# GpSimd's queue in a two-image pipeline: the root of one image's variance moved behind the fourth low-half subtraction

## The chip, the cores and the metric

The program runs on one NeuronCore of a Trainium2 chip. The metric is the device time of one execution in microseconds (us); several executions are timed and their median is given. Five engines have queues of their own and meet only through semaphores: TensorE (PE, its weight loads shown as PEld), VectorE (DVE), ScalarE (ACT), GpSimd (POOL) and SyncE (SP, which issues the DMAs).

## The reference, cut to what matters

The input is 16 images of 256 channels by 32 x 32 pixels. Two blocks follow each other, each on a group-normalised input and each added to its input:

```
x = x + L0_conv(gn(x))      # 1x1 conv, 3 rounds of softmax/mean (EM attention, 32 bases), relu, 1x1 conv, batch norm
x = x + L1_conv(gn(x))      # non-local block: g, theta, phi 1x1 convs, (theta phi / N) g, 1x1 conv, batch norm

def gn(v, G=32, eps=1e-05):               # over groups of 8 channels
    m, s = mean(v), var(v)
    return (v - m) / sqrt(s + eps)
```

The change concerns the second `gn`: its 1/sqrt(variance + eps) for one image, and beside it the split of the first `gn`'s output into halves.

## The kernel before, in words

Images are worked on in 8 pairs; an image is 2 tiles of 128 channels by 1024 pixels, so a pair is 4 tiles (k = 0 to 3). Matrix products take fp32 operands as two fp16 halves: the high half is a rounded copy that ScalarE makes, the low half the difference of value and high half. GpSimd makes the low halves of the normalised tiles: `xl` for the first norm (L428, shown as `x_l<-xs,x_h`, four a pair) and `x1l` for the second (L410, `x_l<-x,x_h`, two an image).

The program is a software pipeline of slots t = -1 to 9, unrolled; `slots` (L288) lists which stages run in each. In slot t the queues carry, interleaved by hand: the first norm of pair t+1 (flag `gn`), the attention rounds of pair t (`em`), the second conv and second norm of pair t-1 (`cv`), whose images are called a = 2t-2 (the older) and b = 2t-1, and the last block of images finished earlier (`lp`, `lq`). Each engine executes its own list strictly in the order written. Flags `cv` and `gn` are both set in slots t = 1 to 6; in slot 1 `lp` is not yet set.

The second norm of image a goes round four engines. TensorE averages over groups (`average_x1`, L1393). VectorE's `group_x1` takes the average out of PSUM (`gm`, L838), squares it (`gsq`, L823), subtracts (`gv`, L825) and adds eps (`gv`, L827, the step called "veps"). GpSimd's `root_x1` raises that to the power -1/2 (`rstd`, L404, 128x2). VectorE's `affine_x1` makes the scale (`gscale`, L860, a tensor_scalar on 128x2 fp32) and shift (`mshift` L861, `gshift` L863). ScalarE then normalises in place (L529) and makes the high halves (`x_h`, L537), one tile after the other; GpSimd makes their low halves (L410); TensorE's `phi_g` (first matmul at L1419) begins with the high halves and ends with the low ones (L1232).

VectorE's list between `group_x1(a)` and `affine_x1(a, 0)` in slots 1 to 6 holds `square_u` (`u` L927 twice, `usq` L930) and two `add_x` (L989), which free a PSUM bank for the last `conv2` product of image b. Later, still in VectorE's order, come `add_mean` (`bias`, L1036, a tensor_tensor of two 128x2 fp32 operands) and the first softmax of the next pair (`soft_shift`, L881).

GpSimd's list in such a slot, before: the low halves of an earlier image (if `lp`), the root of the next pair's first norm (L420, 128x4), `xl` of tiles 0, 1, 2, the root of image a (L404), `xl` of tile 3, the two low halves of image a (L410), the root of image b (L404). The low half of tile 3 is waited for by the fourth DMA transpose of the low halves (`turn_x` on SP, L326) and by the end of the next pair's first logits (`round_logits(g, 0)` on TensorE, L1261 on).

Of the kernel before, what the change touches and what calls it, by code (L numbers as in the profile page):

```python
# [40 lines left out]
PC = PAIR * CT  # L41
# [58 lines left out]
def build(nc, x_dram, pack_dram, out_dram):  # L100
    B = x_dram.shape[0]
    with ExitStack() as ctx:  # L102
# [185 lines left out]
        def slots(slot):  # L288

            pairs = B // PAIR
            slot(-1, em=False, cv=False, lp=False, lq=False, gn=True)
            slot(0, em=True, cv=False, lp=False, lq=False, gn=True)
            slot(1, em=True, cv=True, lp=False, lq=False, gn=True)
            slot(2, em=True, cv=True, lp=True, lq=False, gn=True)
            for t in range(3, pairs - 1):
                slot(t, em=True, cv=True, lp=True, lq=True, gn=True)  # L300
            slot(pairs - 1, em=True, cv=True, lp=True, lq=True, gn=False)
            slot(pairs, em=False, cv=True, lp=True, lq=True, gn=False)
            slot(pairs + 1, em=False, cv=False, lp=True, lq=True, gn=False)
# [86 lines left out]
        @block.gpsimd  # L390
        def _(pool):
            nc.gpsimd.memset(ones16[:, :], 1.0).then_inc(pool_w.sem, 1)
            nc.gpsimd.memset(sixteens[:, :], S_XN).then_inc(pool_w.sem, 1)
            nc.gpsimd.memset(quarters[:, :], S_XN / 64).then_inc(pool_w.sem, 1)
            nc.gpsimd.memset(ones32[:, :], 1.0).then_inc(pool_w.sem, 1)
            nc.gpsimd.memset(minus_half[:, :], -0.5).then_inc(pool_w.sem, 1)
            nc.gpsimd.memset(tiny[:, :], TINY).then_inc(pool_w.sem, 1)
            nc.gpsimd.memset(ident2[:, :, :], 0.0).then_inc(pool_w.sem, 1)
            pool.wait_ge(*pool_w(0, "minus_half"))

            def root_x1(c):

                pool.wait_ge(*vec_gn2(c, "veps"))
                nc.gpsimd.tensor_tensor(rstd2[:, :], gv2[:, :], minus_half[:, 0:CT], ALU.pow).then_inc(pool_gn2.sem, 1)  # L404

            def x1_lo(c, i):

                for ct in range(CT):
                    pool.wait_ge(*act_gn2(c, f"x1h{ct}"))
                    nc.gpsimd.tensor_tensor(x1l[:, i, ct, :], x1[:, i, ct, :], x1h[:, i, ct, :],  # L410
                                            ALU.subtract).then_inc(pool_gn2.sem, 1)

            def slot(t, em, cv, lp, lq, gn):
                a, b, p, q, g = t * PAIR - 2, t * PAIR - 1, t * PAIR - 3, t * PAIR - 5, t + 1
                if lp:
                    x1_lo(p, 1)
                if gn:

                    pool.wait_ge(*vec_gn1(g, "veps"))
                    nc.gpsimd.tensor_tensor(rstd1[:, :], gv1[:, :], minus_half[:, :], ALU.pow).then_inc(pool_gn1.sem, 1)  # L420
                    for k in range(PC):
                        if cv and k == PC - 1:
                            root_x1(a)

                        pool.wait_ge(*act_xh(g, f"xh{k}"))

                        n = N if em else FIRST
                        nc.gpsimd.tensor_tensor(xl[:, k, 0:n], xs[:, k, 0:n], xh[:, k, 0:n],  # L428
                                                ALU.subtract).then_inc(pool_gn1.sem, 1)
                if cv:  # L430
                    if not gn:
                        root_x1(a)
                    x1_lo(a, 0)
                    root_x1(b)

            slots(slot)

        @block.scalar
# [1240 lines left out]
```

## Time and profile before

| | us |
|---|---|
| three runs, median (lowest to highest) | 666.9 (666.64 to 668.42) |
| profiled execution, its own time | 667.26 |
| span of the profiled execution | 665.5 |
| PE busy | 536.5 (81%) |
| DVE busy | 511.6 (77%) |
| ACT busy | 372.5 (56%) |
| POOL busy | 158.2 (24%), of it L428 69.0 and L410 68.9 |

The busy times are unions over an engine's instructions, as shares of the span. A row of a timeline gives the start, the duration (of a run of equal instructions together, with their count at the end), the engine, the line, the operation, what it writes and reads, and in brackets the idle time of the engine before it with what ended it. Starts count from the beginning of the span. The stage of interest returns once a slot, so what one slot gains or loses is multiplied by the number of slots in which it happens.

### The profile page before, as it was taken

Reading aid. Unit: us, or ns where it says so; the run is one execution under the profiler, and the core shown is the slowest. Engines: PE = TensorE matmul, PEld = TensorE weight load, DVE = VectorE, ACT = ScalarE, POOL = GpSimd, SP = SyncE. Lnnn points to the kernel's source line nnn. Section 1 sums busy time; section 2 is a strip of 40 time slices with the busy share of each in tenths; the row PEclk is TensorE's granted clock in tenths of the full one; section 3 lists DMA queues with packets and bytes.
Section 4 is the critical chain, followed back from the end, with each engine's and each line's share of the span. In section 5 each row is a group of like instructions: output and inputs, shape, how many; then the busy total and the mean of one; then the engine's idle time right before and its main releaser. Section 6 shows DMA issues by size and latency. Waiting matters only on the chain. (4 is left out here: it accounts for less than half of the span.)

```text
span 665.5 us, 19373 instructions
## 1 busy us (share of the span) xinstructions
PE 536.5 (81%) x8202; PEld 381.2 (57%) x8202; DVE 511.6 (77%) x1369; ACT 372.5 (56%) x564; POOL 158.2 (24%) x99
## 2 busy tenths in 40 slices
PE   0254557687999799989998998989998999889876
PEld 0153545366576567656765666666765667545543
DVE  5657758868978887888789788978788878867642
ACT  4414726562777467764786378646865423555352
POOL 1500500160205220431134021602052200320220
PEclk9996658698999999999999899999999899999899
DMA  6660190175018800791059303960086004211022
GB/s 263 108 211 1 27 270 24 65 115 204 2 49 169 261 3 3 199 264 48 2 162 233 116 2 116 170 224 2 15 224 146 2 2 160 65 64 64 0 96 96
DMA packets 81270, 70.63 MB, mean 106 GB/s; under 512 B 68640, under 2 KB 68640, under 8 KB 81056
## 3 DMA queue, kind: packets, MB, share of 16 engines
q1 hardware_dynamic: 81184, 69.39, 38.2%
q8 instruction: 65, 1.06, 0.7%
q14 instruction: 21, 0.17, 0.1%
HBM read 35.83 MB, written 16.78 MB: 79 GB/s over the span
## 5 line engine op out<-in xcount | busy, mean ns | idle before, releaser
L410 POOL TENSOR_TENSOR x_l<-x,x_h 128x1024 f16<-128x1024 f32 x32 | 68.9, 2154 | 88.7 <-ACT x_h L537 87.4
L428 POOL TENSOR_TENSOR x_l<-xs,x_h 128x1024 f16<-128x1024 f32 (+1 forms) x32 | 69.0, 2169 | 77.1 <-ACT x_h L524 77.1
L529 ACT ACTIVATE x<-x,gshift,gscale 128x1024 f32<-128x1024 f32 x32 | 39.5, 1235 | 53.7 <-DVE gshift L863 53.7
L997 DVE SCALAR_TENSOR_TENSOR pg_l<-ps,pg_h 128x512 f16<-128x512 f32 x64 | 43.6, 682 | 29.3 <-ACT pg_h L477 29.3
L477 ACT ACTIVATE pg_h<-ps 128x512 f16<-128x512 f32 x64 | 37.6, 596 | 47.0 <-PE ps L1232 47.0
L1226 PE MATMUL ps<-wpg_h,x_h 128*128 128x256 f16 x256 | 60.4, 276 | 0.0
L1226 PE MATMUL ps<-wpg_l,x_h 128*128 128x256 f16 x256 | 60.3, 276 | 0.0
L1226 PE MATMUL ps<-x_h,a_h 128*128 128x512 f16 x128 | 48.9, 382 | 6.0 <-DVE a_h L1020 5.9
L404 POOL TENSOR_TENSOR rstd<-gv,minus_half 128x2 f32<-128x2 f32 x16 | 11.1, 696 | 166.7 <-DVE gv L827 166.7
L1226 PE MATMUL ps<-mp_h,x_h 128*128 128x32 f16 x768 | 42.2, 179 | 10.2 <-ACT x_h L524 8.9
L1226 PEld LDWEIGHTS ps<-mp_h,x_h 128*128 128x128 f16 x768 | 40.6, 97 | 15.3 <-ACT x_h L524 9.0
L1226 PE MATMUL ps<-rec_h,w2t_h 128*128 128x512 f16 x128 | 48.9, 382 | 0.4 <-DVE x L989 0.2
L1226 PE MATMUL ps<-rec_h,w2t_l 128*128 128x512 f16 x128 | 49.1, 384 | 0.0
L1226 PE MATMUL ps<-x_l,a_h 128*128 128x512 f16 x128 | 48.9, 382 | 0.0
L446 ACT ACTIVATE rec_h<-ps 128x512 f16<-128x512 f32 x64 | 35.6, 592 | 16.4 <-PE ps L1369 16.4
L989 DVE SCALAR_TENSOR_TENSOR x<-ps,xres 128x512 f32<-128x512 f32 x64 | 43.2, 684 | 1.9 <-PE ps L1232 1.5
L420 POOL TENSOR_TENSOR rstd<-gv,minus_half 128x4 f32<-128x4 f32 x8 | 8.1, 1008 | 152.6 <-DVE gv L827 152.6
L516 ACT ACTIVATE xs<-image,gshift,gscale 128x1024 f32<-128x1024 f32 (+1 forms) x32 | 37.3, 1192 | 10.9 <-DVE gshift L851 10.6
L1232 PE MATMUL ps<-wpg_h,x_l 128*128 128x256 f16 x256 | 38.9, 275 | 5.5 <-POOL x_l L410 5.5
L1293 PE MATMUL ps<-zz,xt_h 128*128 128x32 f16 x1536 | 43.1, 180 | 0.0
L487 ACT ACTIVATE ob<-ps,bias 128x512 f32<-128x512 f32 x32 | 21.9, 685 | 37.3 <-PE ps L1232 21.4
L978 DVE SCALAR_TENSOR_TENSOR rec_l<-ps,rec_h 128x512 f16<-128x512 f32 x64 | 42.1, 681 | 0.5 <-ACT rec_h L446 0.5
(228 smaller groups left out, 1518.3 us busy)
## 6 DMA issues: line engine op xcount, KB each, us to landing
image<-x_dram SPq DMA_DIRECT2D x16, 1024.0 KB, 7.2
xres<-x_dram SPq DMA_DIRECT2D x16, 1024.0 KB, 7.7
out_dram<-pack SPq DMA_DIRECT2D x16, 512.0 KB, 6.5
out_dram<-ob SPq DMA_DIRECT2D x16, 512.0 KB, 6.6
pack<-pack_dram SPq DMA_DIRECT2D x1, 1280.0 KB, 11.7
pack<-pack_dram SPq DMA_DIRECT2D x1, 939.0 KB, 4.7
xt_h<-x_h SPq DMA_TRANSPOSE x32, 4.1
xt_l<-x_l SPq DMA_TRANSPOSE x32, 3.4
```

Source lines behind the costliest of these rows:

```text
L410: nc.gpsimd.tensor_tensor(x1l[:, i, ct, :], x1[:, i, ct, :], x1h[:, i, ct, :], ALU.subtract).then_inc(pool_gn2.sem, 1)
L428: nc.gpsimd.tensor_tensor(xl[:, k, 0:n], xs[:, k, 0:n], xh[:, k, 0:n], ALU.subtract).then_inc(pool_gn1.sem, 1)
L446: nc.scalar.activation(rh[:, ct, h * HALF:(h + 1) * HALF], ps[:, 4 + j % 2, :], ACT.Relu).then_inc(act_cv.sem, 1)
L477: nc.scalar.activation(ph[:, 2 * j:2 * j + 2, :].rearrange("p t c -> p (t c)"), ps[:, 4 + j % 2, :], ACT.Copy, scale=S_PHI / (S_XN * S_W)) ...
L516: nc.scalar.activation(xs[:, k, 0:n], x[:, k, 0:n], ACT.Identity, bias=gshift1[:, k:k + 1], scale=gscale1[:, k:k + 1]).then_inc(act_gn1.se ...
L529: nc.scalar.activation(x1[:, i, ct, :], x1[:, i, ct, :], ACT.Identity, bias=gshift2[:, ct:ct + 1], scale=gscale2[:, ct:ct + 1]).then_inc(a ...
L978: nc.vector.scalar_tensor_tensor(rl[:, ct, h * HALF:(h + 1) * HALF], ps[:, 4 + j % 2, :], 0.0, rh[:, ct, h * HALF:(h + 1) * HALF], ALU.max ...
L989: nc.vector.scalar_tensor_tensor(x1[:, i, ot, h * HALF:(h + 1) * HALF], ps[:, 2 + j % 2, :], 1.0 / (S_M * S_Z * S_W2), xres[:, CT * i + ot ...
L997: nc.vector.scalar_tensor_tensor(pl[:, 2 * j:2 * j + 2, :].rearrange("p t c -> p (t c)"), ps[:, 4 + j % 2, :], S_PHI / (S_XN * S_W), ph[:, ...
L1226: nc.tensor.matmul(out, p, q, start=start and i == j == 0, stop=False, skip_group_check=True)
L1232: last = nc.tensor.matmul(out, p, q, start=False, stop=i == len(terms) - 1, skip_group_check=True)
L1293: last = nc.tensor.matmul(v_ps[:, ct, i, :], xth[:, CT * i + ct, tile, :], zz[:, i, tile, q, :], start=False, stop=tile == NT - 1 and q == ...
```

## The change

In slots 1 to 6 GpSimd makes all four low halves of the next pair in a row and takes image a's root after them; before, the root stood between the third and the fourth. Slots 7 and 8, which have `cv` without `gn`, keep their order. Nothing is added or removed.

```diff
                     for k in range(PC):
-                        if cv and k == PC - 1:
-                            root_x1(a)
 
                         pool.wait_ge(*act_xh(g, f"xh{k}"))
...
                 if cv:
-                    if not gn:
-                        root_x1(a)
+                    root_x1(a)
                     x1_lo(a, 0)
                     root_x1(b)
```

GpSimd's rows of a slot with both flags, before (`rstd1` and `vec_gn1` belong to the first norm, `rstd2` and `vec_gn2` to the second; `act_xh` and `act_gn2` tell of ScalarE's high halves):

```order
L420 TENSOR_TENSOR rstd1<-gv1,minus_half 128x4 [waits vec_gn1]
L428 TENSOR_TENSOR x_l<-xs,x_h 128x1024 [waits act_xh] x3
L404 TENSOR_TENSOR rstd2<-gv2,minus_half 128x2 [waits vec_gn2]
L428 TENSOR_TENSOR x_l<-xs,x_h 128x1024 [waits act_xh]
L410 TENSOR_TENSOR x1_l<-x1,x1_h 128x1024 [waits act_gn2] x2
L404 TENSOR_TENSOR rstd2<-gv2,minus_half 128x2 [waits vec_gn2]
L410 TENSOR_TENSOR x1_l<-x1,x1_h 128x1024 [waits act_gn2] x2
```

And the same place now (the lines after the edit are two lower at L428 and three lower behind it):

```order
L420 TENSOR_TENSOR rstd1<-gv1,minus_half 128x4 [waits vec_gn1]
L426 TENSOR_TENSOR x_l<-xs,x_h 128x1024 [waits act_xh] x4
L404 TENSOR_TENSOR rstd2<-gv2,minus_half 128x2 [waits vec_gn2]
L410 TENSOR_TENSOR x1_l<-x1,x1_h 128x1024 [waits act_gn2] x2
L404 TENSOR_TENSOR rstd2<-gv2,minus_half 128x2 [waits vec_gn2]
L410 TENSOR_TENSOR x1_l<-x1,x1_h 128x1024 [waits act_gn2] x2
```

The fourth `x_l` has passed the first `rstd2`, in each of the six slots; nothing else moved on GpSimd, and the lists of the other engines hold the same instructions in the same order.

VectorE's rows in slot 1, from the group average of image a to its shift, the same before and now but for the line numbers:

```order
L838 TENSOR_REDUCE gm2<-ps 128x4 [waits pe_gn2]
L823 TENSOR_TENSOR gsq2<-gm2 128x2 [waits vec_gn2]
L825 TENSOR_TENSOR gv2<-gm2,gsq2 128x2 [waits vec_gn2]
L827 TENSOR_SCALAR gv2<-gv2 128x2 [waits vec_gn2]
L927 SCALAR_TENSOR_TENSOR u<-ratio,b1s,ps 128x64 [waits pe_em]
L927 SCALAR_TENSOR_TENSOR u<-ratio,b1s,ps 128x64
L930 TENSOR_TENSOR usq<-u 128x128 [waits vec_em]
L989 SCALAR_TENSOR_TENSOR x1<-ps,xres 128x512 [waits xres_loaded1,pe_cv] x2
L860 TENSOR_SCALAR gscale2<-rstd2 128x2 [waits pool_gn2]
L861 TENSOR_TENSOR mshift2<-gm2,beta0 128x2
L863 SCALAR_TENSOR_TENSOR gshift2<-mshift2,gscale2 128x2 [waits vec_gn2]
```

Nothing moved here; what stands beside these rows on GpSimd did. `gv2` of L827 is what `rstd2` waits for, and `rstd2` (through `pool_gn2`) is what L860 waits for.

## Rows read from the trace of the kernel before

**Rows 1.** Windows of slots 3 and 4: length, busy by engine, granted clock, DMA.
```profile
260.90:331.50 70.60, 64.08 (x1024) 45.94 (x1023) 59.97 (x164) 46.49 (x72) 19.46 (x11) 1.00 0.47 121
331.50:403.20 71.70, 65.17 (x1025) 46.69 (x1023) 60.15 (x164) 46.58 (x72) 19.52 (x12) 0.98 0.44 119
```
**Rows 2.** Timeline of TensorE, slot 2 and, last, slot 1: start, duration, instruction, idle before.
```profile
212.01 0.38 PE L1226 MATMUL ps<-rec_h,w2t_h 128*128 128x512 f16 x1
...
216.79 0.59 PE L1232 MATMUL ps<-x_h,a_l 128*128 128x512 f16 x2
218.37 0.38 PE L1419 MATMUL ps<-brow,sixteens 128*128 128x512 f16 x1 [0.99 <-ACT lnn L468]
...
220.37 0.61 PE L1232 MATMUL ps<-wpg_h,x_l 128*128 128x256 f16 x4 [0.75 <-POOL x_l L410]
...
148.41 0.38 PE L1419 MATMUL ps<-brow,sixteens 128*128 128x512 f16 x1 [2.49 <-ACT lnn L468]
```
**Rows 3.** Timeline of ScalarE, slot 2.
```profile
205.18 1.99 ACT L524 ACTIVATE x_h<-xs 128x1024 f16<-128x1024 f32 x2
...
213.56 1.24 ACT L529 ACTIVATE x<-x,gshift,gscale 128x1024 f32<-128x1024 f32 x1 [2.79 <-DVE gshift L863]
...
217.05 1.06 ACT L537 ACTIVATE x_h<-x 128x1024 f16<-128x1024 f32 x1
```
**Rows 4.** Timeline of GpSimd, slots 0, 1 and 2.
```profile
76.68 6.32 POOL L428 TENSOR_TENSOR x_l<-xs,x_h 128x1024 f16<-128x1024 f32 x3 [0.29 <-ACT x_h L524]
...
133.41 4.23 POOL L428 TENSOR_TENSOR x_l<-xs,x_h 128x1024 f16<-128x1024 f32 x2 [1.50 <-ACT x_h L524]
140.50 0.69 POOL L404 TENSOR_TENSOR rstd<-gv,minus_half 128x2 f32<-128x2 f32 x1 [2.86 <-DVE gv L827]
141.16 2.13 POOL L428 TENSOR_TENSOR x_l<-xs,x_h 128x1024 f16<-128x1024 f32 x1
...
204.22 4.33 POOL L428 TENSOR_TENSOR x_l<-xs,x_h 128x1024 f16<-128x1024 f32 x2 [0.69 <-ACT x_h L524]
210.45 0.70 POOL L404 TENSOR_TENSOR rstd<-gv,minus_half 128x2 f32<-128x2 f32 x1 [1.89 <-DVE gv L827]
211.12 2.13 POOL L428 TENSOR_TENSOR x_l<-xs,x_h 128x1024 f16<-128x1024 f32 x1
215.97 4.34 POOL L410 TENSOR_TENSOR x_l<-x,x_h 128x1024 f16<-128x1024 f32 x2 [2.73 <-ACT x_h L537]
```
**Rows 5.** Timeline of VectorE, slot 2.
```profile
209.81 0.16 DVE L823 TENSOR_TENSOR gsq<-gm 128x2 f32<-128x2 f32 x1
...
210.20 0.17 DVE L827 TENSOR_SCALAR gv<-gv 128x2 f32<-128x2 f32 x1
...
210.99 1.28 DVE L989 SCALAR_TENSOR_TENSOR x<-ps,xres 128x512 f32<-128x512 f32 x2
212.18 1.08 DVE L860 TENSOR_SCALAR gscale<-rstd 128x2 f32<-128x2 f32 x1
...
213.36 0.16 DVE L863 SCALAR_TENSOR_TENSOR gshift<-mshift,gscale 128x2 f32<-128x2 f32 x1
...
216.53 1.58 DVE L1036 TENSOR_TENSOR bias<-bias_a,mres 128x2 f32<-128x2 f32 x1
```
**Rows 6.** Lines L860 and L823 in the whole run: ns min/median/max, starts, forms.
```profile
L860 DVE TENSOR_SCALAR gscale<-rstd x16: 159/169/1086, 142.2 to 636.2; 128x2 f32<-128x2 f32 x16
...
L823 DVE TENSOR_TENSOR gsq<-gm x24: 160/160/163, 15.5 to 634.9; 128x2 f32<-128x2 f32 x16, 128x4 f32<-128x4 f32 x8
```
**Rows 7.** Timeline of VectorE, slot 1, slot 6 and, last, slot 0.
```profile
139.86 0.16 DVE L823 TENSOR_TENSOR gsq<-gm 128x2 f32<-128x2 f32 x1
...
142.23 1.08 DVE L860 TENSOR_SCALAR gscale<-rstd 128x2 f32<-128x2 f32 x1
...
496.73 1.08 DVE L860 TENSOR_SCALAR gscale<-rstd 128x2 f32<-128x2 f32 x1
...
81.39 1.76 DVE L930 TENSOR_TENSOR usq<-u 128x128 f32<-128x128 f32 x1
```

## The prediction

> **What bounds the kernel now.** I read the windows of the slots first, then TensorE's timeline in one slot for its waits, then the queues that end these waits, backwards: ScalarE, GpSimd, VectorE.
>
> The windows say that slots repeat: slot 3 lasts 70.60 us and TensorE is busy for 64.08 us of it [rows 1]. So the kernel is a cycle in which TensorE waits at a few places for the other engines; only what shortens one of those waits, or makes a new one, changes the time. Two of them belong to the second norm of image a. In slot 2 TensorE stands idle 0.99 us ahead of L1419 and 0.75 us ahead of L1232 at 220.37 [rows 2]. The reader is to see whose work ends them. L1419 is the start of `phi_g(a)`, which needs both high halves. The profile names ScalarE's `lnn`, but ScalarE's second `x_h` of L537 ends at 217.05 + 1.06 = 218.11, and TensorE starts at 218.37 after stepping through its semaphore waits [rows 2, 3]. The second wait is for GpSimd's low halves, which start at 215.97 and end at 220.31 [rows 4]. Both hang on one moment: ScalarE starts L529 at 213.56 after 2.79 us of idleness, ended by `gshift`, which VectorE finishes at 213.36 + 0.16 = 213.52 [rows 3, 5].
>
> What makes `gshift` late is two rows above it: `gscale` (L860), two numbers a partition, takes 1.08 us [rows 5], where the median of its 16 is 0.169 us [rows 6]. It ends at 212.18 + 1.08 = 213.26, and GpSimd's fourth `x_l`, which began at 211.12, ends at 213.25 [rows 4, 5]. The pair ends together in slot 1 as well: 143.31 and 143.29 [rows 4, 7]. All six slots with the changed order show it (slot 6 is the last of them [rows 7]). So VectorE's tiny tensor_scalar stands still while GpSimd subtracts. That is the stall which the change can remove: 1.08 - 0.17 = 0.91 us a slot.
>
> **The change, part by part.** One subtraction, 2.13 us, moves ahead of a root, 0.70 us; nothing is added. On GpSimd the fourth `x_l` can start as soon as the third ends, if its high half is there: ScalarE ends the fourth `x_h` at 205.18 + 1.99 = 207.17, the third `x_l` ends at 204.22 + 4.33 = 208.55 [rows 3, 4]. So in slot 2 it runs from 208.55 to 210.68, not from 211.12 to 213.25. In front of the old place GpSimd had waited 1.89 us for "veps" [rows 4], and the subtraction fills that hole. No DMA is issued by the moved step. SP's queue gets the fourth low half 2.57 us earlier and TensorE's first logits do too, but neither waited for it in this slot: the two waits above are TensorE's only ones in the stretch, and the transposes that SP issues ahead of the fourth one are still under way when the low half is made, early or late. I cost that at nothing; what hides it is TensorE's own work from 212.01 to 217.38 [rows 2].
>
> *Slot 1.* There the third `x_l` ends at 133.41 + 4.23 = 137.64, so the fourth would end at 139.77, before `gsq` starts at 139.86 [rows 4, 7]. VectorE's chain to "veps" is untouched, the root starts as before at 140.50, ends at 141.19, and `gscale` at 142.23 meets an idle GpSimd: it ends at 142.40, not at 143.31, a gain of 0.91 us. TensorE's wait ahead of `phi_g` is 2.49 us there [rows 2], so it can take all of it.
>
> *Slots 2 to 6.* Here VectorE is earlier relative to GpSimd: `gsq` starts at 209.81 [rows 5], in the middle of the moved subtraction (208.55 to 210.68). Whether `gsq` then waits is not to be read from `gsq` itself: all 24 of it take 0.160 to 0.163 us [rows 6], none under a subtraction. The nearest rows bound it. From below: no wait at all, 0.16 us. From above: `bias` (L1036), a tensor_tensor of two fp32 operands of 128x2 like `gsq`, takes 1.58 us from 216.53 and ends at 218.11, as the first low half of L410 (215.97 and half of 4.34: 218.14) does [rows 4, 5]. `usq` (L930), a tensor_tensor that multiplies a tile by itself as `gsq` does, took 1.76 us in slot 0 from 81.39 to 83.15, where three subtractions ended at 83.00 [rows 4, 7]. I take the wait: form and operands of `gsq` are those of these two rows. Ended as `gscale` is, within 0.02 us of the subtraction, `gsq` ends at 210.70 instead of 209.97, 0.73 us late.
>
> The Trainium skill, page "SBUF — State Buffer", section "Who interferes with whom", puts it as a lock: a VectorE instruction with two inputs in SBUF contends with a GpSimd instruction that reads SBUF, and the one that comes second is blocked for all of the other's duration. This trace agrees with it at `bias` (1.58 us [rows 5]); no run here yet shows `gsq` itself. By that rule `gsq` waits and the sum is the one below; were it to hold for `gscale` alone, the sum would be that of the first rival.
>
> What is queued behind `gsq` moves with it: "veps", `u`, `usq`, two `add_x`, then `gscale`. "veps" ended at 210.37 [rows 5], now 211.10; the root of 0.70 us then ends near 211.9, still ahead of `gscale`, which starts at 212.18 + 0.73 = 212.91. GpSimd is idle by then, so `gscale` takes 0.17 and ends at 213.08 instead of 213.26. **Net: 0.18 us earlier** in each of five slots; most of the stall has only changed places.
>
> Who waits for the instructions that come 0.73 us late? TensorE's last `conv2` product of image b needs the bank freed by the first of the two `add_x`: that ends at 210.99 + 0.68 = 211.67, then 212.40, and the product starts at 212.01 now [rows 2, 5]. It would start near 212.45, 0.44 us late, and with it all that follows up to 216.79 + 0.59 = 217.38, then 217.82. But TensorE would be released into `phi_g` at 218.37 - 0.18 = 218.19 [rows 2]. The 0.99 us wait covers the 0.44; 0.37 us is left. Were the cover gone altogether, a steady slot would lose 0.44 us instead of gaining 0.18.
>
> **Sum.** 0.91 + 5 x 0.18 = 1.81 us less. The profiled execution took 667.26 us, so 665.45; it stands 0.36 above the median of the three runs, 666.9, from which I predict 666.9 - 1.8 = **665.1 us**. With the ends of the row bounds, a steady slot gains between 0.91 (no wait of `gsq` or "veps") and 0.05 (release 0.15 late, as `usq` shows): -0.91 - 4.55 = -5.5 us and -0.91 - 0.25 = -1.2 us. What a gain after `gshift` is worth further on depends on nothing else being late next: TensorE's next waits in the slot are for GpSimd's low halves, which shift alike.
>
> **Rivals.** *First, no wait of `gsq` (chance 0.08).* Then `gshift` comes 0.91 us earlier in all six slots: 666.9 - 5.5 = 661.4 us. TensorE's waits of 0.99 and 2.49 us [rows 2] would allow it. Against it stand `bias` and `usq`. If `gsq` passes and only "veps" (a tensor_scalar like `gscale`) is held until 210.70, a slot gains 0.91 - 0.33 = 0.58: 663.1 us; I count it here.
>
> *Second, slot 1 gains and the five steady slots nothing (0.15).* Either the release is late as in `usq`, or the 0.18 us goes into a wait elsewhere: 666.9 - 0.9 = 666.0 us.
>
> *Third, the clock turns it into a loss (0.14).* TensorE's granted clock is 1.00 in slot 3 and 0.98 in slot 4: so for a part of slot 4 TensorE had the lower of its two levels, 1.2 and not 2.4 GHz, and the slot lasted 71.70 instead of 70.60 us [rows 1]. Such a fall costs 1.1 us. The change shifts every wait of TensorE by up to 1.8 us by the end and makes a new one of 0.44 us in five slots. Slots 2 and 3 have no fall now; if they get one each, and one more slot does, 3 x 1.1 - 1.8 = +1.5: 668.4 us, slower. It decides from two falls more than now (+0.4 us). For it: a fall can come or go by how waits lie in time. Against it: the sum of TensorE's waits gets smaller, and falls can vanish as well as come.
>
> *Fourth, the root waits behind a late fourth `x_h` (0.05).* The root has 212.91 - 211.9 = 1.0 us to spare and ScalarE is 208.55 - 207.17 = 1.38 us early, so ScalarE would have to be 2.4 us late; beyond this each microsecond costs five: 2 us late past that point would make 677. Nothing in ScalarE's rows points there.
>
> That the change does nothing is excluded: GpSimd's list has the new order in six slots.
>
> **How the numbers follow.** The forecast has the rest, 0.58: 665.1 us. Its own range, one clock fall less or one more, is 664.0 to 666.2. A measurement of this kernel can tell about 0.3% from no change, 2.0 us, so faster means under 664.9 and slower over 668.9. The forecast lies at that edge: of its 0.58 I give 0.26 to faster, 0.32 to same. The first rival adds 0.08 to faster; the second 0.15 to same; of the third, 0.10 is same and 0.04 slower; of the fourth, 0.02 and 0.03. Together 0.34, 0.59, 0.07. The range 663.1 to 667.3 takes in the forecast, the "veps" case, the second rival and a clock with two falls more (667.3), and leaves out the first rival's full gain and the two losses.
>
> **What the changed profile would show.** Right: `gscale` at 0.17 us in slots 1 to 6; `gsq` at 0.16 in slot 1 and near 0.9 us in slots 2 to 6, ending with the fourth `x_l`; that subtraction starting right behind the third; TensorE's wait ahead of L1419 at about 1.6 us in slot 1 and 0.4 in slot 2, with a new wait of about 0.4 us ahead of the last `conv2`. Wrong: `gsq` at 0.16 us under a subtraction (first rival); the wait ahead of L1419 gone and `phi_g` later than before relative to `average_x1` (the cover was too short); slots of 71.7 us in places where they were 70.6 (the clock).

## The result and the profile after

| | before | after |
|---|---|---|
| median of 7 runs each, us | 666.9 | 663.61 |
| lowest to highest | 665.8 to 669.68 | 662.32 to 665.11 |
| profiled execution, its own time | 667.26 | 662.54 |
| its span | 665.5 | 660.6 |

The ratio is 0.9939 with a 95% interval of 0.9922 to 0.9957: the change makes the kernel faster by 4.1 us (2.9 to 5.2). The medians alone differ by 3.3 us. The forecast was 1.8 us less.

First the place itself. The timeline of GpSimd in the kernel after, slots 1 and 2:

```profile
132.49 6.32 POOL L426 TENSOR_TENSOR x_l<-xs,x_h 128x1024 f16<-128x1024 f32 x3 [1.50 <-ACT x_h L521]
139.58 0.70 POOL L404 TENSOR_TENSOR rstd<-gv,minus_half 128x2 f32<-128x2 f32 x1 [0.76 <-DVE gv L824]
...
201.85 6.43 POOL L426 TENSOR_TENSOR x_l<-xs,x_h 128x1024 f16<-128x1024 f32 x3 [0.70 <-ACT x_h L521]
208.78 0.70 POOL L404 TENSOR_TENSOR rstd<-gv,minus_half 128x2 f32<-128x2 f32 x1 [0.50 <-DVE gv L824]
```

And the timeline of VectorE in the same two slots (lines are three lower than before):

```profile
138.94 0.16 DVE L820 TENSOR_TENSOR gsq<-gm 128x2 f32<-128x2 f32 x1
...
141.31 0.16 DVE L857 TENSOR_SCALAR gscale<-rstd 128x2 f32<-128x2 f32 x1
...
207.44 0.86 DVE L820 TENSOR_TENSOR gsq<-gm 128x2 f32<-128x2 f32 x1
...
210.51 0.16 DVE L857 TENSOR_SCALAR gscale<-rstd 128x2 f32<-128x2 f32 x1
210.77 0.16 DVE L860 SCALAR_TENSOR_TENSOR gshift<-mshift,gscale 128x2 f32<-128x2 f32 x1
```

Slot 1 has no stall left: the subtractions end at 132.49 + 6.32 = 138.81, `gsq` starts at 138.94. In slot 2 `gsq` lasts 0.86 us and ends at 208.30, where the subtractions end (201.85 + 6.43 = 208.28); `gscale`, 1.08 us before [rows 5, 7], takes 0.16. The stall has moved from `gscale` to `gsq`. By the Trainium skill, page "SBUF — State Buffer", section "Who interferes with whom", a VectorE instruction with two SBUF inputs contends with a GpSimd instruction that reads SBUF; the 0.86 us agree, while beside GpSimd's root, which reads SBUF too, `usq` was not held (last section). The whole run, by source line (count: min/median/max ns):

```profile
L857 DVE TENSOR_SCALAR gscale<-rstd x16: 158/169/171, 141.3 to 631.4; 128x2 f32<-128x2 f32 x16
...
L820 DVE TENSOR_TENSOR gsq<-gm x24: 160/163/865, 15.5 to 630.0; 128x2 f32<-128x2 f32 x16, 128x4 f32<-128x4 f32 x8
```

No `gscale` is over 171 ns any more (maximum before: 1086 [rows 6]), and `gsq` now reaches 865 (163 before).

TensorE's timeline, two rows of slot 1 and then four of slot 2:

```profile
146.57 0.38 PE L1416 MATMUL ps<-brow,sixteens 128*128 128x512 f16 x1 [1.56 <-ACT lnn L465]
...
148.57 1.03 PE L1229 MATMUL ps<-wpg_h,x_l 128*128 128x256 f16 x4 [0.75 <-POOL x_l L410]
...
209.45 0.66 PE L1315 MATMUL ps<-usq,ones 128*128 128x64 f32 x4 [0.15 <-DVE usq L927]
210.15 0.38 PE L1223 MATMUL ps<-rec_h,w2t_h 128*128 128x512 f16 x1
...
215.77 0.38 PE L1416 MATMUL ps<-brow,sixteens 128*128 128x512 f16 x1 [0.26 <-ACT lnn L465]
...
217.77 0.61 PE L1229 MATMUL ps<-wpg_h,x_l 128*128 128x256 f16 x4 [0.75 <-POOL x_l L410]
```

The wait ahead of `phi_g` shrank from 2.49 to 1.56 us in slot 1 and from 0.99 to 0.26 in slot 2; the wait for low halves stays 0.75 in both kernels [rows 2]. New is the wait of 0.15 us for `usq`, one of the instructions queued behind `gsq`.

Now the slots. For lengths I take the distance between the starts of GpSimd's L420, the first instruction of its slot that every kernel here has in the same form. The windows between them, after (slots 1 to 5; length, busy by engine, granted clock, DMA):

```profile
118.10:187.90 69.80, 57.89 (x938) 40.88 (x936) 54.93 (x155) 42.03 (x64) 19.38 (x12) 0.91 0.36 92
187.90:258.30 70.40, 64.40 (x1024) 46.06 (x1023) 59.78 (x163) 46.51 (x72) 19.45 (x11) 1.00 0.45 114
258.30:329.30 71.00, 64.99 (x1024) 46.63 (x1023) 59.91 (x164) 46.55 (x72) 19.53 (x11) 0.98 0.47 121
329.30:399.80 70.50, 64.50 (x1025) 46.05 (x1023) 59.89 (x164) 46.61 (x72) 19.55 (x12) 1.00 0.44 121
399.80:470.20 70.40, 64.40 (x1024) 46.08 (x1023) 59.78 (x164) 46.52 (x72) 19.50 (x11) 1.00 0.45 121
```

Of before, the three of its slots that did not stand ahead of the prediction, 1, 2 and 5 (3 and 4 are in [rows 1]):

```profile
119.00:190.20 71.20, 58.47 (x937) 41.41 (x936) 55.54 (x155) 41.95 (x64) 19.33 (x11) 0.86 0.36 90
190.20:260.90 70.70, 64.17 (x1025) 45.98 (x1023) 60.05 (x164) 46.58 (x72) 19.51 (x12) 1.00 0.44 113
...
403.20:474.80 71.60, 65.09 (x1024) 46.63 (x1023) 60.10 (x164) 46.55 (x72) 19.52 (x12) 0.98 0.45 119
```

Read the granted clock beside the length. Before, slots 2 to 5 were 70.66, 70.64, 71.67 and 71.58 us long: two at 1.00, two at 0.98. After, 70.46, 71.01, 70.46 and 70.45: one at 0.98. Where both stand at 1.00 the change is worth 0.18 to 0.21 us a slot; a slot at 0.98 lasts 0.9 to 1.0 more in the kernel before and 0.55 more in the kernel after. The 4.9 us between the two spans are, from these starts: 0.92 ahead of slot 1, where the programs are still the same; 1.46 in slot 1; 2.17 in slots 2 to 5, of which 4 x 0.2 is the gain at a clock of 1.00 and the rest is falls (two before cost 1.9 together, the one after 0.55); 0.30 behind the last L420 (slot 6 and the end). So two profiles alone can't tell what the change saves from what the clock gave. Nor can the mean granted clock of a whole execution: of the seven of the kernel after, the shortest (662.32 us) had 0.943 and the longest (665.11 us) 0.956, and in both profiles most of the low clock lies in the first quarter of the span.

### The profile page after: what moved, and what is told of

Its sections match the earlier page's. It is cut to its first block and busy times, and to the rows that moved or that the text cites. A ratio compares the mean times of both kernels' runs of the same rounds, so it can differ in the third digit from the quotient of the medians.

```text
span 660.6 us, 19373 instructions
## 1 busy us (share of the span) xinstructions
PE 535.1 (81%) x8202; PEld 379.6 (57%) x8202; DVE 510.2 (77%) x1369; ACT 372.6 (56%) x564; POOL 158.4 (24%) x99
## 3 DMA queue, kind: packets, MB, share of 16 engines
q8 instruction: 65, 1.06, 0.7%
## 5 line engine op out<-in xcount | busy, mean ns | idle before, releaser
L420 POOL TENSOR_TENSOR rstd<-gv,minus_half 128x4 f32<-128x4 f32 x8 | 8.1, 1010 | 151.7 <-DVE gv L824 151.7
```

## The experiments

Two theories. **A**: the prediction's steps are right, 0.9 us in slot 1 and 0.2 in each of five slots, about 1.9 in all; what the measurement shows beyond this is TensorE's clock, which falls less often or for less time. **B**: the change saves more in its slots than these steps say, whatever the clock does: 3.3 us over six slots are 0.55 each. All kernels compute everything; fillers add matmuls whose result nobody reads.

Slot lengths in us, from the timelines of GpSimd (the last column runs from the sixth L420 to the end of the span):

| profile | order | fillers | slot 1 | 2 | 3 | 4 | 5 | rest |
|---|---|---|---|---|---|---|---|---|
| before | old | none | 71.27 | 70.66 | 70.64 | 71.67 | 71.58 | 190.71 |
| after | new | none | 69.81 | 70.46 | 71.01 | 70.46 | 70.45 | 190.41 |
| e1 | new in 1, old in 2-6 | none | 69.80 | 70.68 | 71.50 | 71.35 | 71.22 | 188.95 |
| e2 | old in 1, new in 2-6 | none | 73.08 | 71.52 | 71.40 | 71.17 | 71.07 | 187.96 |
| e3 | old | two waits, slots 1-6 | 70.74 | 70.66 | 70.67 | 70.68 | 70.67 | 191.56 |
| e4 | new | the same | 69.81 | 70.45 | 70.45 | 70.47 | 70.45 | 188.00 |
| e5 | old | and the end | 72.10 | 70.65 | 70.65 | 70.66 | 70.66 | 188.17 |
| e6 | new | and the end | 70.01 | 70.44 | 70.43 | 70.43 | 70.42 | 187.96 |
| e11 | old | and slot 1's wait | 70.74 | 70.67 | 70.66 | 70.67 | 70.67 | 188.19 |
| e12 | new | and slot 1's wait | 69.81 | 70.44 | 70.46 | 70.44 | 70.46 | 188.01 |

**The change in slot 1 alone, and in slots 2 to 6 alone.** Against the kernel before, e1 (e2 has `t == 1` in the first place and `t != 1` in the second):

```diff
-                        if cv and k == PC - 1:
+                        if cv and k == PC - 1 and t != 1:
                             root_x1(a)
...
-                    if not gn:
+                    if not gn or t == 1:
                         root_x1(a)
```

> The new order in slot 1 alone; slots 2 to 6 keep the old one. Theory A (the change itself is worth 0.91 us in slot 1 and 0.18 us in each of slots 2 to 6, 1.8 us; the rest of the measured 3.3 us is TensorE's granted clock, which fell in fewer slots): 0.9 us faster, 666.0 us, and by about 1 us more or less for each slot in which the clock falls less or more often; gscale of image a takes 0.17 us in slot 1 and 1.08 us in slots 2 to 6; a slot without a fall of the clock lasts 70.6 us as before, one with a fall about 71.6 us. Theory B (the new order saves about 0.55 us in every changed slot, by something that the two waits on VectorE do not show): 0.55 us faster, 666.3 us, with slots 2 to 6 as before.

> The new order in slots 2 to 6 alone; slot 1 keeps the old one. Theory A: 0.9 us faster from the five slots, 666.0 us, plus or minus the falls of the clock; slots 2 to 6 last 70.45 us where the clock does not fall; gscale takes 1.08 us in slot 1 and 0.17 us in slots 2 to 6, gsq 0.16 us in slot 1 and 0.86 us in slots 2 to 6. Theory B: 5 x 0.55 = 2.75 us faster, 664.2 us, with slots of 70.1 us.

e1 took 664.79 us, ratio 0.996 [0.9944, 0.9976]; e2 665.08, ratio 0.9969 [0.9953, 0.9986]. The stalls do as the steps say, slot by slot: in e2 `gsq` takes 0.16 us in slot 1 and 0.86 in slots 2 to 6, `gscale` 1.08 in slot 1 and 0.157 behind it. The times say less: by the ratios 2.7 and 2.1 us, together 4.7, with intervals of more than 1 us to either side. By their middle values each half gains more than its 0.9 or 1.0 us, and the profiles don't show it in the place of the change: e2, which has the new order in slots 2 to 6, has these slots at 71.07 to 71.52, half a microsecond and more above most of those of the kernel after. The first windows of e2, slots 1 and 2:

```profile
118.80:191.90 73.10, 59.55 (x937) 42.16 (x935) 55.74 (x156) 41.99 (x64) 19.39 (x12) 0.86 0.35 88
...
191.90:263.40 71.50, 65.50 (x1024) 46.83 (x1023) 59.90 (x164) 46.52 (x72) 19.48 (x11) 0.98 0.44 112
```

Slot 2 is at 0.98 here with the order that has it at 1.00 in the kernel after. So the clock has to be taken out before a slot can be read.

**The clock held up in the slots.** Where the falls of slots 4 and 5 of the kernel before begin, its TensorE timeline, here in slot 4, has two waits for VectorE:

```profile
372.95 0.28 PE L1226 MATMUL ps<-wwt_h,mat_h 128*128 128x256 f16 x1 [0.75 <-DVE mat_l L1007]
374.51 0.28 PE L1226 MATMUL ps<-uu_h,wth_h 128*128 128x256 f16 x1 [0.69 <-DVE gm L838]
```

Windows of the same stretch of before show what follows them, 0.50 of the clock from about 374.7 to 378:

```profile
373.00:374.70 1.70, 1.01 (x7) 0.64 (x8) 1.44 (x7) 0.00 (x0) 0.00 (x0) 0.99 0.00 0
374.70:376.00 1.30, 1.30 (x18) 0.99 (x17) 0.46 (x4) 0.00 (x0) 0.70 (x1) 0.50 0.00 0
376.00:378.00 2.00, 2.00 (x65) 2.00 (x63) 1.27 (x6) 1.24 (x1) 0.00 (x0) 0.50 0.00 0
```

The length of these waits alone does not decide: they are 0.74 and 0.69 us in slot 2 of e2, where the clock falls behind them, and 0.75 and 0.70 in slot 2 of the kernel after, where it does not. Into these two waits, ahead of `apply_ww` and of `apply_theta`, both orders get the same three needless matmuls each, in slots 1 to 6. The wait ahead of `phi_g` gets none.

```diff
+            def fill(g, count):
+                pe.wait_ge(*act_s0(g, "zhi0"))
+                pe.wait_ge(*vec_s0(g, "zlo0"))
+                for _ in range(count):
+                    nc.tensor.matmul(ps[:, 0, :], ones16[:, :], wpg[0][:, :, :], start=True, stop=True)
...
+                if cv and gn:
+                    fill(g, 3)
                 if cv:
...
                     average_x1(b, act_out(p, "out2") if lp else vec_gn2(a, "grp"))
+                if cv and gn:
+                    fill(g, 3)
```

> The old order, and in slots 1 to 6 TensorE does three needless matmuls (128 x 512 fp16, into a bank that nobody reads) in each of its two waits of about 0.7 us near the slot's end, ahead of apply_ww and of apply_theta for image a; the output is the same. Theory A: the granted clock no longer falls behind these waits, so slots 2 to 6 all last 70.6 us and the run is faster than the kernel before by about 1 us for each fall that it had, 2 to 3 us: 664 us. Theory B: the falls do not matter, so nothing changes: 666.9 us, or up to 1 us slower for the added matmuls.

> The new order with the same needless matmuls in TensorE's two waits. Theory A: with the falls gone on both sides the new order is worth its own 1.8 us and no more: e4 is 1.8 us faster than e3, slots 2 to 6 last 70.45 us against 70.65 us, slot 1 is 0.9 us shorter. Theory B: e4 is 3.3 us faster than e3.

e3 (old order) took 663.17 us, ratio 0.9944 [0.9924, 0.9964]; e4 (new order) 659.73, ratio 0.989 [0.9868, 0.9912]. The slots are what was wanted: 70.66 to 70.68 in the old order, 70.45 to 70.47 in the new, none with a fall. That refutes B: a steady slot saves 0.2 us, not 0.55. Yet the medians differ by 3.44, where A's sum is about 1.9. Both profiles have slots 1 to 5 as A wants them (0.93 + 4 x 0.21 = 1.77 apart); the rest is in the last column, 191.56 against 188.00, where no filler stood: e3 has three stretches at the lower clock there, e4 none.

**The end filled too.** Fillers at more places, in slots 7 to 9, the same in both orders:

```diff
+            def fill_end(e, count):
+                pe.wait_ge(*vec_em(e, "vlo2"))
+                for _ in range(count):
+                    nc.tensor.matmul(ps[:, 0, :], ones16[:, :], wpg[0][:, :, :], start=True, stop=True)
...
+                if lp and not gn:
+                    fill_end(B // PAIR - 1, 2 if em else 11 if cv else 5)
                 if lp:
-                    result(p, 1, 0, None)
+                    result(p, 1, 0, None, between=5 if em and not gn else 0)
...
+                if lp and not cv:
+                    fill_end(B // PAIR - 1, 4)
                 if lp:
-                    phi_g(p, 1, 0, vec_cv(a, "rl2") if cv else None)
+                    phi_g(p, 1, 0, vec_cv(a, "rl2") if cv else None, between=0 if cv else 3)
...
+                    fill_end(B // PAIR - 1, 3)
                     result(a - 2, 0, 0, None)
```

> The old order with needless matmuls in TensorE's waits of slots 1 to 6 as in e3, and also in its long waits of slots 7 to 9 (2 to 11 of them ahead of or inside result and phi_g); the output is the same. Theory A (the change's own saving is 0.93 us in slot 1 and 0.21 us in each of slots 2 to 6, as the slots of e3 and e4 show, and all the rest is the granted clock, lately in slots 7 to 9): no fall of the clock after slot 1, the stretch after the last rstd1 shorter than the 191.6 us of e3 by about 1 us for each of its three falls, 188.3 us; in all 1 us faster than e3's median, 662 us. Theory B (the new order saves something in slots 7 to 9 as well): as e3.

> The new order with the same needless matmuls as e5. Theory A: e6 is faster than e5 by 0.93 + 5 x 0.21 = 2.0 us and no more; the stretch after the last rstd1 differs by the 0.2 us of slot 6. Theory B: by 3.4 us, as e4 against e3.

e5 took 663.01 us, ratio 0.9924 [0.9901, 0.9947]; e6 660.55, ratio 0.9882 [0.9859, 0.9905]. The ends are now 188.17 and 187.96, 0.21 apart, which is slot 6's share. The medians differ by 2.46. What is left over is in slot 1: 72.10 against 70.01, 2.09 instead of 0.93. There the old order has its 2.49 us wait, unfilled.

**Slot 1's wait filled too.** On top of the last pair, 8 matmuls in the old order and 5 in the new, whose wait is shorter:

```diff
+                if cv and em and not lp:
+                    pe.wait_ge(*vec_gn2(a, "grp"))
+                    for _ in range(8):
+                        nc.tensor.matmul(ps[:, 6, :], ones16[:, :], wpg[0][:, :, :], start=True, stop=True)
                 if cv:
```

> e5 and, in slot 1, eight needless matmuls more in TensorE's wait of 2.5 us ahead of phi_g for image a. Theory A (all that goes beyond 0.93 + 5 x 0.21 us is the granted clock; what e5 and e6 still differ by beyond it sits in slot 1): the clock no longer stays low for 6.8 us from the end of that wait, slot 1 takes 70.0 to 70.8 us instead of 72.1, and the run is 1 us faster than e5, 662 us. Theory B: slot 1 stays near 72 us.

> e6 and, in slot 1, five needless matmuls more in the same wait, which is 1.6 us long in the new order. Theory A: 2.0 us faster than e11, 0.93 us of it in slot 1 and 0.21 us in each of slots 2 to 6. Theory B: 2.5 us or more.

e11 took 662.39 us, ratio 0.9926 [0.9903, 0.995]; e12 660.01, ratio 0.9896 [0.987, 0.9922]. Neither profile has a fall between 136 us and TensorE's last product. The row of the page that gives the granted clock in 40 slices, for e11:

```profile
PEclk9996668799999999999999999999999999999999
```

The same row for e12:

```profile
PEclk9986658689999999999999999999999999999999
```

And for the kernel after, which has no fillers:

```profile
PEclk9975658799999999998999999999999899999899
```

The 8s behind the start are gone. Slots 1 to 3 of e11, by windows:

```profile
118.20:189.00 70.80, 60.10 (x952) 40.98 (x951) 55.92 (x156) 42.08 (x64) 19.40 (x12) 0.93 0.36 91
189.00:259.70 70.70, 65.47 (x1030) 46.32 (x1029) 60.08 (x164) 46.60 (x72) 19.53 (x12) 1.00 0.46 113
259.70:330.30 70.60, 65.36 (x1030) 46.27 (x1029) 59.98 (x164) 46.49 (x72) 19.48 (x11) 1.00 0.45 121
```

The same three windows of e12:

```profile
118.40:188.20 69.80, 59.41 (x948) 41.04 (x947) 54.78 (x156) 42.07 (x64) 19.37 (x12) 0.91 0.36 92
188.20:258.60 70.40, 65.71 (x1030) 46.40 (x1029) 59.77 (x164) 46.50 (x72) 19.48 (x11) 1.00 0.44 114
258.60:329.10 70.50, 65.80 (x1031) 46.42 (x1029) 59.88 (x164) 46.59 (x72) 19.51 (x12) 1.00 0.45 121
```

In both, slot 1 still begins at a lower clock, up to about 135 us, which is why it reads 0.93 and 0.91. With all three kinds of fillers the orders differ by 0.93 in slot 1, by 0.20 to 0.23 in slots 2 to 5 and by 0.18 in the rest: 1.98 us in the profiles, 2.4 by the medians. That is theory A with the clock taken out. And the clock's part can be read from the ratios: fillers alone make the old order 0.74% faster (4.9 us, 3.3 to 6.5), and the new one goes from 0.9939 to 0.9896, 2.9 us. So the falls that fillers can remove cost about 4.9 us in the old order and 2.9 in the new; the 2 us between them is what the change gained beyond its own 2, though each of these numbers is uncertain by more than 1 us.

Where in slot 1 the clock's part arises, e2, e3 and e5 show, which have the same old order and the same unfilled wait there. Windows of e2 around the end of that wait:

```profile
148.00:149.40 1.40, 1.08 (x9) 0.81 (x9) 0.33 (x1) 1.01 (x4) 1.30 (x2) 1.00 1.08 207
149.40:152.80 3.40, 2.70 (x13) 1.65 (x12) 3.13 (x10) 1.11 (x2) 0.86 (x1) 0.50 0.98 171
152.80:156.20 3.40, 3.40 (x19) 2.39 (x17) 2.41 (x5) 1.08 (x2) 0.00 (x0) 0.50 1.00 380
156.20:158.00 1.80, 1.80 (x18) 1.49 (x17) 0.27 (x1) 0.60 (x1) 0.00 (x0) 1.00 1.00 412
```

Windows of e3 at the same place:

```profile
147.00:148.60 1.60, 0.80 (x7) 0.65 (x8) 0.05 (x1) 1.49 (x4) 1.50 (x2) 0.99 0.82 178
148.60:152.00 3.40, 2.98 (x15) 1.68 (x13) 3.16 (x10) 1.11 (x2) 1.14 (x1) 0.50 0.98 211
152.00:154.00 2.00, 1.80 (x17) 1.23 (x16) 1.93 (x7) 0.98 (x2) 0.00 (x0) 1.00 1.01 358
```

A later window of e5, which has the fillers of e3:

```profile
153.00:156.50 3.50, 3.50 (x20) 2.49 (x18) 2.37 (x5) 1.08 (x2) 0.00 (x0) 0.52 1.02 378
```

And one of the kernel before, further on in the slot:

```profile
164.00:166.00 2.00, 2.00 (x66) 2.00 (x63) 1.77 (x6) 1.24 (x1) 0.00 (x0) 0.50 0.02 4
```

The wait is 2.48 us in e2 and e3 and 2.49 in e5, and behind it TensorE is at 0.50, 1.2 instead of 2.4 GHz, in all three. In e3 it is back before 154 and the slot lasts 70.74 us, as in e11 without any fall. In e2 and e5 it is back only past 156; in e5, where nothing else falls in the rest of the slot, the slot lasts 72.10, 1.36 more. A second stretch at 0.50, from about 163 to 166.5 us, stands behind the slot's two later waits, which e3 and e5 fill and before and e2 do not: before, whose first stretch was over by 153, lasts 71.27, and e2, which has the long first stretch and the second, 73.08. So the old order without a filler in the long wait has slots of 71.27, 73.08, 70.74 and 72.10 (before, e2, e3, e5), the new one 69.81, 69.80, 69.81 and 70.01 (after, e1, e4, e6): means of 71.80 and 69.86, 1.94 apart, 0.93 of it the step and 1.0 the clock. None of the four profiles with the shorter wait has a long first stretch or a second one, though after and e1 have the two later waits unfilled as well. That the shorter wait is the reason is not shown: the long stretch came in two of four profiles against none of four, and equal waits (e3, e5) were followed by a short one and a long one.

**Can the rest of the stall go?** `gsq` still stands still for 0.7 us. First try, on the kernel after: `group_x1(a)` moved forward in VectorE's list, so that `gsq` comes before the run of three subtractions.

```diff
                     mat_parts(p)
-                if cv and not em:
+                if cv and (gn or not em):
                     group_x1(a)
...
                     uu_parts(p)
-                if cv and em:
+                if cv and em and not gn:
                     group_x1(a)
```

> The new order, and VectorE takes the group average and variance of image a (gm, gsq, gv, veps) ahead of rec_lo(b, 2) instead of behind uu_parts in slots 1 to 6. If gsq is late because it stands still under the fourth subtraction, it now runs ahead of the second one, at 0.16 us; gscale comes about 0.85 us earlier in slots 2 to 6 and 0.7 us earlier in slot 1, and the run is about 5 us faster than the changed kernel, 658.7 us, give or take a fall of the clock. If the 0.86 us of gsq hid behind something else, slots 2 to 6 stay at 70.45 us and the run at 663.6 us.

> e7 with the needless matmuls of e5. With the clock out of the way it is 5 us faster than e6 if the step of e7 is worth 0.85 us in each of slots 2 to 6 and 0.7 us in slot 1, so about 654 us; equal to e6 if gsq was not what held gshift back.

e7 took 666.02 us, ratio 0.9972 [0.9949, 0.9994], and e8, with the fillers of e6, 661.94, ratio 0.9906 [0.9885, 0.9927]: both slower than their partners, after and e6, where about 5 us less had been expected. Slots 2 to 5 of e8 last 70.89 or 70.90 us instead of 70.43. The timeline of VectorE in slot 2 of e8 shows it (the three subtractions run from 202.12 to 208.62):

```profile
201.56 0.16 DVE L820 TENSOR_TENSOR gsq<-gm 128x2 f32<-128x2 f32 x1
...
202.62 1.92 DVE L1147 COPY zz<-zz 128x1024 f16<-128x1024 f16 x1
204.47 0.21 DVE L902 TENSOR_SCALAR mass<-ps 128x64 f32<-128x64 f32 x1
204.71 0.55 DVE L905 RECIPROCAL imass<-mass 128x64 f32<-128x64 f32 x1
205.30 1.29 DVE L907 TENSOR_SCALAR ratio<-imass 128x64 f32<-128x64 f32 x1
206.51 0.29 DVE L913 TENSOR_TENSOR ps<-ps,imass 128x128 f32<-128x128 f32 x1
```

`gsq` is free, but the four instructions of `group_x1` that now stand ahead of the copy have pushed it past the start of the subtractions: it takes 1.92 us, and `ratio` 1.29.

Second try: behind `soft_lo(t, 2)` come first `group_x1(a)` and then the copy, so that both fall near the hole of 0.70 us in which GpSimd waits for its second high half; the instructions that stood ahead of them follow.

```diff
-                if lp:
-                    mat_parts(p)
-                if cv and not em:
+                if cv and (gn or not em):
                     group_x1(a)
-                if cv:
-                    rec_lo(b, 2)
                 if em:
...
                     nc.vector.tensor_copy(zp[:, :, 2 * K:4 * K], zp[:, :, 0:2 * K]).then_inc(vec_em.sem, 1)
+                if lp:
+                    mat_parts(p)
+                if cv:
+                    rec_lo(b, 2)
+                if em:
                     mean_mass(t, 2)
...
                     uu_parts(p)
-                if cv and em:
+                if cv and em and not gn:
                     group_x1(a)
```

> The new order, and on VectorE, in slots 1 to 6, the group average and variance of image a directly behind soft_lo(t, 2), then the copy of the probabilities (zdup), and only then mat_parts and rec_lo(b, 2). In e7 the copy had come too late by 0.5 us, behind the start of the second subtraction, and stood still 1.5 us; here both the four small steps and the copy should end before that subtraction starts. If standing still beside GpSimd is the whole story: the copy 0.42 us, gsq 0.16 us, gshift 0.85 us earlier than in the changed kernel, slots 2 to 6 about 69.6 us, the run about 4 to 5 us faster than the changed kernel, 659 us. If the group steps are early but something else then holds gshift, slots stay at 70.45 us and the run at 663.6 us. If the copy still comes too late, slots of 70.9 us as in e7.

> e9 with the needless matmuls of e5, so with the clock mostly out of the way: 4 to 5 us faster than e6, about 656 us, if e9's step works; as e6, 660.5 us, if something else holds gshift.

e9 took 656.96 us, ratio 0.9847 [0.9818, 0.9875]; e10, with fillers, 654.48, ratio 0.9808 [0.9783, 0.9834]. Both beat the kernel after; e10 is 12.8 us faster than before by its ratio. VectorE's timeline in slot 2 of e10:

```profile
200.63 0.41 DVE L820 TENSOR_TENSOR gsq<-gm 128x2 f32<-128x2 f32 x1
...
201.34 0.42 DVE L1143 COPY zz<-zz 128x1024 f16<-128x1024 f16 x1
...
209.32 0.15 DVE L857 TENSOR_SCALAR gscale<-rstd 128x2 f32<-128x2 f32 x1
...
209.56 0.16 DVE L860 SCALAR_TENSOR_TENSOR gshift<-mshift,gscale 128x2 f32<-128x2 f32 x1
```

The copy takes 0.42 us, `gsq` catches only the end of the first subtraction, and `gshift` starts 21.85 us after the slot's L420 (at 187.71); in the kernel after it was 210.77 - 187.84 = 22.93. The slot is shorter by nearly the same: 69.38 us in e10 against 70.44 in e6, 1.06 less. That is more than the 0.85 expected: `ratio` takes 0.27 us too, where it took 0.51 in the kernel after. A part of the stall is left and has moved once more, to `usq`: 0.59 us instead of 0.29, ending 0.15 behind the subtractions.

## Why the prediction was wrong in its size

- **What stalls, and where the stall goes: right.** `gscale` takes 0.16 us in all six slots, `gsq` 0.16 in slot 1 and 0.86 in slots 2 to 6 (forecast: near 0.9), ending with the subtraction. The first rival, no wait of `gsq`, falls with that.
- **The terms of a slot: right.** Forecast 0.91 in slot 1 and 0.18 in the others; with the clock taken out 0.93 and 0.18 to 0.23. The own saving is 2.0 us where 1.81 stood. Against the slot's L420, `gshift` starts 210.77 - 187.84 = 22.93 us after it in slot 2, where it was 213.36 - 190.22 = 23.14, so 0.21 earlier. The second rival, nothing in the steady slots, falls too.
- **The cover: right, and a little thinner than said.** TensorE's last `conv2` product starts 22.31 us after L420 instead of 21.79, so 0.52 late, where 0.44 was forecast; the expected new wait of 0.4 us ahead of it is not there. TensorE already waits 0.15 us for `usq` ahead of L1315, which the prediction did not look at, and L1315 and the product then start 0.70 us apart instead of 0.47. The wait ahead of `phi_g` is 0.26 us (0.37 forecast) in slot 2 and 1.56 (about 1.6) in slot 1.
- **The root: right.** It follows the fourth subtraction and waits 0.50 us for "veps" in slot 2; no high half was late.
- **The clock: the step that failed.** The sum holds nothing for it: the prediction let it enter as one fall more or less around the sum, and as a rival only towards a loss. It named that falls can vanish but gave the case no price. The ratio is 2.3 us beyond the sum (1.1 to 3.4). In place of that step the runs showed a gain: with the waits filled in both orders the two are 1.98 us apart in the profiles and 2.4 by the medians, close to the sum, so most of what lies beyond it goes with the falls. About 1 us of it, by the means of four profiles each, lies in slot 1, where stretches at 1.2 GHz cost the old order 0.5 to 2.3 us in three of four profiles and the new one at most 0.2. The new wait that was to bring falls is only 0.15 us long, and no fall of the kernel after in slots 2 to 6 begins there. The prediction's own sign for the clock did appear, towards the other side of the balance: slot 3 went from 70.64 to 71.01 us with a fall, while slots 4 and 5 lost theirs.
- **A near hit by another way.** The median of 663.61 us lies close to the 663.1 that the prediction gave for "veps" alone being held. That is not what happened, as `gsq` was held for 0.70 us.
- **What stays open.** Why the old order has more low stretches in slot 1, and whether the falls in slots 2 to 9 are fewer because of the new order or by chance. The table shows no such effect: without fillers, of slots 2 to 5 the old order has a fall in two (before) and three (e1), the new one in one (after) and four (e2). And the first 0.9 us of the difference between the two profiled spans lies ahead of slot 1, where the programs do the same.

## What to carry to other kernels

Look for VectorE instructions far longer than the median of their line that end together with a GpSimd subtraction, and before moving one of the two, list what will then stand beside the subtraction: here the stall went one instruction back, and in e7 to a copy. Price TensorE's waits twice, by their length and by the clock that may fall behind them, the second as a range with both signs, as equal waits were followed by a fall in one execution and by none in another; compare slots at a granted clock of 1.00 with each other before a difference of a few microseconds is put down to an edit.

## What the runs showed of the hardware that was not expected

- Needless matmuls in TensorE's waits made the old order 4.9 us faster (0.9926), without any instruction of use coming earlier in a slot at full clock (slot 2: 70.67 us in e11, 70.66 before).
- Beside GpSimd's subtraction a fp16 copy of 128x1024 took 1.92 us instead of 0.42, a tensor_scalar of 128x64 1.29 instead of 0.27 in e10; a reciprocal of 128x64 (0.55) and a tensor_tensor with a PSUM source (0.29) took the same as without.
- A stretch at 1.2 GHz behind a wait of 2.48 us that was over before 154 us cost slot 1 nothing (e3, 70.74 us); one behind a wait of 2.49 us that lasted past 156 cost 1.4 us (e5, 72.10).
- Two waits of 0.75 and 0.69 us, 1.6 us apart, in an otherwise busy TensorE were followed by a stretch at 1.2 GHz (before, slot 4) and the slot by a loss of 1.0 us; waits of 0.75 and 0.70 us were followed by none (after, slot 2).
- GpSimd's root (128x2, 0.70 us) did not hold VectorE as its subtraction does: `usq`, with two SBUF inputs, ran wholly beside it in slot 2 of the kernel after (209.11 to 209.40; root 208.78 to 209.48) in its usual 0.29 us.
